# A graph layer on one core: 13 counted chunks per block instead of 12, packed at a pitch of 136 columns

### What does this kernel compute?

```python
h = jnp.maximum(_layernorm(x, axis=-1), 0.0)
degs = segment_sum(ones, dst, num_segments=N)
norm = jnp.maximum(degs, 1.0) ** (-0.5)
edge_in = jnp.concatenate([h[dst], h[src]], axis=-1)
msg = edge_in @ W.T + b
msg = (norm[src] * norm[dst])[:, None] * msg
x = x + segment_sum(msg, dst, num_segments=N)
```

### What does the change do?

A counted block has 13 chunks, a step 37: 24 gathered and 13 counted. The block's matrix A gets a pitch of 136 columns; the chunks' 14-column strips may reach into the last 8, and the matmul takes columns 0 to 127 alone. The two buffers of A now reach 784 words past the region EX of XE, and the work buffers behind them move by as much. A further check, that no real place lies at column 128 or beyond, joins the sum of checks. From REAL_CH = 1563 and CS = 12 it follows that S = (1563 - 12) // 37 = 41 and that 34 chunks are left over, in turns of 12, 12 and 10. The 6 builds of a step's second turn stand in slots 0, 2, 3, 5, 7, 8.

```diff
-    GP = 12
+    GP = 13
...
-    LAST_OFF = P - W14
+    PITCH = P + 8
+    LAST_OFF = PITCH - W14
...
-        return [(s + 1, q) for q in ((0, 1, 2, 3, 4, 5, 6), (7, 8, 9, 10, 11))[i]]
+        return [(s + 1, q) for q in ((0, 1, 2, 3, 4, 5, 6), (7, 8, 9, 10, 11, 12))[i]]
...
-        return {12: range(12), 7: (0, 1, 3, 5, 7, 8, 10), 5: (0, 2, 3, 5, 7), 0: ()}[len(BUILDS[r])]
+        return {13: (0, 0, 1, 2, 3, 4, 5, 6, 7, 8, 9, 10, 11), 7: (0, 1, 3, 5, 7, 8, 10), 6: (0, 2, 3, 5, 7, 8), 0: ()}[len(BUILDS[r])]
...
-        AW = HI * P // 2
-        A = [EX[:, i * AW:(i + 1) * AW].bitcast(bf16).rearrange("p (h c) -> p h c", c=P) for i in range(2)]
-        carve = [0]
+        AW = HI * PITCH // 2
+        A = [XE[:, i * AW:(i + 1) * AW].bitcast(bf16).rearrange("p (h c) -> p h c", c=PITCH) for i in range(2)]
+        carve = [2 * AW - XW]
...
+                act.wait_ge(act_step, 8)
+                A_.activation(w1, offs[:, :, GP:GP + 1], ACT.Relu, bias=limits[:, 4:5],
+                              accum_out=outside[:, 8:9]).then_inc(outside_ready, 1)
...
-                    V.memset(A[i][:, :, CLEAR:P], 0.0).then_inc(a_clear, 1)
+                    V.memset(A[i][:, :, CLEAR:PITCH], 0.0).then_inc(a_clear, 1)
...
-                        last = T.matmul(DENSE[s % 2][:, 0:3 * (D + 1)], A[s % 2][:, h, :], H3[:, h, 0:3 * (D + 1)],
+                        last = T.matmul(DENSE[s % 2][:, 0:3 * (D + 1)], A[s % 2][:, h, 0:P], H3[:, h, 0:3 * (D + 1)],
                                         start=(h == 0), stop=(h == HI - 1), skip_group_check=True)
```

More of the change, by code:

```diff
@@ L275, in gnn_layer @@
         a_first_i = sb("a_first_i", [P, 2], i32)
-        limits = sb("limits", [P, 4], f32)
-        outside = sb("outside", [P, 9], f32)
+        limits = sb("limits", [P, 5], f32)
+        outside = sb("outside", [P, 10], f32)
         flag = sb("flag", [1, 2], f32)
@@ L791, in check_places @@
                 act.wait_ge(act_step, 7)
-                A_.activation(w1, offs[:, :, GP - 1:GP], ACT.Relu, scale=-1.0, bias=limits[:, 3:4],
-                              accum_out=outside[:, 7:8]).then_inc(outside_ready, 1)
+                column(A_.activation(w1, offs[:, :, GP - 1:GP], ACT.Relu, scale=-1.0, bias=limits[:, 3:4],
+                                     accum_out=outside[:, 7:8]))
+                act.wait_ge(act_step, 8)
+                A_.activation(w1, offs[:, :, GP:GP + 1], ACT.Relu, bias=limits[:, 4:5],
+                              accum_out=outside[:, 8:9]).then_inc(outside_ready, 1)
             for u in range(NU + 1):
@@ L905, in _ @@
             V.memset(limits[:, 3:4], float(FIRST_OFF))
+            V.memset(limits[:, 4:5], -float(P))
             dve.wait_ge(consts, 5)
@@ L1027, in _ @@
                     dve.wait_ge(outside_ready, 1)
-                    link(V.tensor_reduce(outside[:, 8:9], outside[:, 0:8], AX.X, ALU.add))
+                    link(V.tensor_reduce(outside[:, 9:10], outside[:, 0:9], AX.X, ALU.add))
                     V.memset(rel2[P // 2:P, REAL_CH - 1:REAL_CH], FAR)
@@ L1326, in _ @@
                     pe.wait_ge(deg_ready, PAIRS)
-                    T.transpose(DEG[0:1, 0:P], outside[:, 8:9], ident[:, :]).then_inc(outside_turned, 1)
+                    T.transpose(DEG[0:1, 0:P], outside[:, 9:10], ident[:, :]).then_inc(outside_turned, 1)
             quick = flag_value(pe)
```

### What does the profiler show before the change?

The page is one execution under the profiler, slowest core; times in us unless marked ns, Lnnn a source line. Parts: engine busy times, 40 slices in busy tenths (PEclk is TensorE's granted clock), DMA queues, the critical chain, the costliest instruction groups (busy, mean ns, idle before and its releaser), DMA issues.

```text
span 1579.4 us, 27819 instructions
## 1 busy us (share of the span) xinstructions
PE 1394.0 (88%) x8258; PEld 808.7 (51%) x8258; DVE 905.5 (57%) x1957; ACT 859.4 (54%) x1726; POOL 1195.0 (76%) x1251
## 2 busy tenths in 40 slices
PE   6735479999999999999999999999999999999996
PEld 5524235555555555555555555555555555555553
DVE  7956646555556555555655565646555645565542
ACT  4427466555555655556565555555555565555640
POOL 7997277777777777777777777777777777777775
PEclk8867889999999999999999999999999999999998
DMA  8122923333333333333333333333333333333332
GB/s 209 46 56 67 252 70 94 87 94 88 90 89 98 87 93 92 92 93 90 89 97 87 92 89 96 87 92 88 95 90 91 91 90 92 94 93 92 92 87 74
DMA packets 131063, 149.43 MB, mean 95 GB/s; under 512 B 21868, under 2 KB 113964, under 8 KB 130718
## 3 DMA queue, kind: packets, MB, share of 16 engines
q0 software_dynamic: 50256, 104.06, 26.0%
q1 hardware_dynamic: 80656, 43.57, 10.4%
HBM read 124.99 MB, written 22.56 MB: 93 GB/s over the span
## 4 chain that ended last, share of the span: by engine, by line
PE 42%; POOL 30%; issue 12%; DMA 7%; DVE 6%; ACT 2%; ACTq 0%; SPq 0%; POOLq 0%; DVEq 0%
POOL XE L680 22%; PE bank L1417 22%; PE bank L1408 10%; PE bank L1397 6%; DMA XE<-table,srci 5%; POOL XE L598 5%; PE bank L1428 3%; DVE XE L1174 2%; DVE XE L1169 1%; DVE XE L1168 1%; DVE XE L1154 1%; DMA table<-HB 1%; ACT XE L841 1%; DVE XE L1170 1%; PE bank L1280 1%
## 5 line engine op out<-in xcount | busy, mean ns | idle before, releaser
L680 POOL DMA_INDIRECT XE<-table,srci x1047 | 1050.5, 1003 | 351.1 <-issue 293.2
L841 ACT CAST XE<-bank 128x462 f32 (+1 forms) x1548 | 769.0, 579 | 583.4 <-PE bank L1408 579.8
L1417 PE MATMUL bank<-HB,XE 128*128 128x387 bf16 x4214 | 862.3, 327 | 1.0 <-ACT XE L841 1.0
L1417 PEld LDWEIGHTS bank<-HB,XE 128*128 128x128 bf16 x4214 | 409.6, 97 | 286.2 <-ACT XE L841 1.3
L1154 DVE TENSOR_SCALAR XE<-XE,rel 128x1372 bf16<-128x1372 f16 x516 | 302.5, 593 | 275.7 <-PE bank L1408 273.3
L1408 PE MATMUL bank<-XE 128*128 128x462 bf16 (+1 forms) x1548 | 397.2, 358 | 23.7 <-DVE XE L1154 20.3
L1397 PE MATMUL bank<-XE 128*128 128x387 bf16 x1047 | 342.4, 327 | 74.1 <-DMA XE<-table,srci 36.3
L1408 PEld LDWEIGHTS bank<-XE 128*128 128x128 bf16 x1548 | 144.5, 97 | 168.9 <-DVE XE L1154 37.2
L1168 DVE COPY XE<-bank 128x129 f32<-128x129 f32 x131 | 37.8, 288 | 293.9 <-PE bank L1397 283.6
L1397 PEld LDWEIGHTS bank<-XE 128*128 128x128 bf16 x1047 | 101.2, 97 | 195.1 <-issue 84.1
L1139 DVE TENSOR_TENSOR XE<-bank,rel 128x1536 bf16<-128x1536 f32 x88 | 152.6, 1734 | 0.0
(11 more groups left out here) (155 smaller groups left out, 452.3 us busy)
## 6 DMA issues: line engine op xcount, KB each, us to landing
XE<-table,srci POOLq DMA_INDIRECT x1047
table<-HB SPq DMA_DIRECT2D x5, 1358.0 KB, 10.3
XE<-in_x SPq DMA_DIRECT2D x97, 64.0 KB
XE<-own_rows SPq DMA_DIRECT2D x97, 64.0 KB
out_nodes<-XE SPq DMA_DIRECT2D x97, 64.0 KB, 1.7
XE<-in_x SPq DMA_DIRECT2D x6, 896.0 KB, 11.1
own_rows<-XE SPq DMA_DIRECT2D x5, 896.0 KB, 4.7
table<-HB SPq DMA_DIRECT2D x1, 1455.0 KB, 14.6
```

The source lines that it names most:

```text
L680: pool.indirect_dma_start(G[:, n % SLOTS, :], None, table3[:, :], bass.IndirectOffsetOnAxis(ap=srci[:, c0 + j:c0 + j + 1], axis=0)).then_i ...
L841: A_.copy(A[s % 2][:, h0:h1, bass.ds(column, W14)], BUILD[i][:, 0:(h1 - h0) * W14].rearrange("p (h w) -> p h w", w=W14)).then_inc(counts_m ...
L1417: last = T.matmul(DENSE[s % 2][:, 0:3 * (D + 1)], A[s % 2][:, h, :], H3[:, h, 0:3 * (D + 1)], start=(h == 0), stop=(h == HI - 1), skip_gro ...
```

### How fast was the old version?

| what | value |
|---|---|
| median of the runs | 1576.02 us |
| profiled execution | 1581.23 us, span 1579.4 us, mean granted clock 0.968 |
| TensorE matmuls | 1394.0 us busy, 88% |
| GpSimd | 1195.0 us busy, 76% |
| VectorE | 905.5 us busy, 57% |
| ScalarE | 859.4 us busy, 54% |
| DMA | 149.43 MB moved |
| chain that ended last | PE 42%, POOL 30%, issue 12%, DMA 7%, DVE 6% |

### Faster or slower?

New time over old: 0.9933, so faster.

The change makes the kernel faster by 10 us: 1566.48 us (1565.52 to 1567.35, four runs) against 1576.33 us (1575.46 to 1580.11), ratio 0.9933 with a 95% interval of 0.9916 to 0.9950. The profiled executions took 1566.78 us (span 1565.0) and 1581.23 us (span 1579.4). That of before lies 5 us above its median, so the two traces differ by 4 to 5 us more than the medians do. The mean granted clock of TensorE fell from 0.968 to 0.954, but not where steps run: it is 1.00 in both from 800 to 1200 us. Nearly all of the difference lies in the chunks left over behind the steps, where it is 0.58 for 46 us after and 0.69 for 13 us before, and there the gathered matmuls wait for their transfers in any case.

What follows compares the result with a forecast made beforehand. The prediction took GpSimd's gathers to bound the kernel, with TensorE close behind. Terms of -22, -1.5, +4, +2 and about +1 us summed to -16.5 us, giving 1560 us, range 1548 to 1573.

Steps and rivals of the forecast that it cites:

- 17 gathers fewer are worth 22 us: GpSimd, whole run: 1047 gathers become 1030, each 1.308 us on the path, so -22 us.
- The new build fits into TensorE's 1.8 us of idle time per step, so GpSimd stays the limit: TensorE in each step: one chunk more built, 3 x 0.253 = 0.76 us, fits into 1.8 us idle.
- the 196 dropped matmuls are worth little: TensorE, matmuls on the counts: 4214 become 4018, worth little since TensorE isn't first; no size given.
- Stretching of gathers beside VectorE adds 4 us: GpSimd's gathers in the steps: stretching of 1.3 us per step grows a twelfth, 0.1 us x 41 = +4 us.
- A gather costs 1.308 us whatever TensorE does: GpSimd in the long stage: 329.6 / 252 = 1.308 us per gather, so 24 gathers make a step of 31.4 us.
- The start costs 3 us: Before the dense blocks: thirteenth build ahead of the first block +2 us, wider clearing and longer lists about +1 us.
- It ends slower if TensorE becomes the limit, at 32.3 us per step: Steps: eviction waits and new build eat 1.8 us; 41 x 0.8 = 33 us more, about 1592 us; chance slower 0.08.

### Why was the prediction right, and where a step of it was off?

The prediction was 1560 us with a range of 1548 to 1573; the measured time is 1566.48 us, on the forecast side and inside the range. The main cause of the gain is the one forecast: two steps fewer and 31 chunks more at the end make 17 gathers fewer for GpSimd, at 1.308 us each 22 us. Of these 10 us arrived. The rest was given back in two places: with the thirteenth build TensorE took over the pace of the steps, and GpSimd's first gather comes 4 us later.

The two traces show the account on GpSimd itself. Its gathers were busy 1050.5 us before and 1030.4 us after, 20.1 us less. Its pauses between them took 318.8 and 322.4 us: 17 fewer at 0.305 us, but 8.9 us of new waiting for a free slot of the ring, of which the kernel before has none. With the first gather 4.2 us later, the last one ended 12.4 us earlier, and the work behind it took 9.0 us instead of 11.0. That makes 14.4 us between the traces; the medians differ by 10, as the profiled run of before was 5 us above its median.

That the time came within 7 us of the forecast was in part luck. In the traces the steps grew by 11 us where 4 had been set down, and the start by 5 where it was 3; the end grew by only 32 us where 39 had been set down.

- **"17 gathers fewer are worth 22 us."** It holds in size. With the thirteenth build alone left out, and everything else of the change in place, the kernel took 1552.8 us, 0.984 of the kernel before or 25 us less, with steps of 31.25 us at GpSimd's pace and no wait for a slot. The 25 us are not the gathers alone: this kernel's steps are also 0.14 us shorter than those of before, and its first gather comes 4.5 us later. In the chunks left over the gathers are 1.25 us apart, as forecast. Against 31 x 1.25 = 39 us the end of the trace grew by 32 us; GpSimd went into them with 6 gathers in hand instead of 2, which is 5 of the 7 us.

- **"The new build fits into TensorE's 1.8 us of idle time per step, so GpSimd stays the limit."** This step failed, and it is the largest part of what is missing. The idle time was not free time: after the change, when TensorE sets the pace, it still stands idle 18.3 of 400 us (800 to 1200 us), 1.5 us per step. Those are waits that it has at any pace, above all for the one-hot matrices that VectorE writes and at the start of a turn of 12 gathered chunks. From the starts of the matmuls, 0.57 us per step of the kernel before can be read as waiting for transfers: by that much the gathered matmuls with only dense ones between them came later than the 0.82 us of a run without waits, and after the change they no longer do. The change brings 0.98 us: 0.58 us for the three matmuls of the new build, 0.24 us in which they wait for ScalarE's evictions of the build just before, and 0.16 us elsewhere in the step. Of the last, 0.12 us lie where the summed rows are placed by f32 matmuls, 16.2 of them per step instead of 15.0, as a block of 13 chunks reaches over more tiles. So 0.98 - 0.57 = 0.41 us show: the step grew from 31.42 to 31.83 us, GpSimd got 11 chunks ahead instead of 2 to 4 and was held by its ring. TensorE's share of the chain of work that ended last went from 42 to 71%. That TensorE leads is shown by taking work from it: the kernel after with 8 of the 98 dense matmuls of a block left out has 54 us less of TensorE's work and took 1552.4 us, 14 to 15 us less, the same as without the thirteenth build; there GpSimd's pace takes over. With it fell "the 196 dropped matmuls are worth little": once TensorE leads, its work counts, and its busy time fell from 1394.0 to 1382.2 us.

- **"Stretching of gathers beside VectorE adds 4 us."** The stretching did not grow: the mean gather took 1002 ns before and 1003 ns after. The +4 us stood in the sum where TensorE's new lead, put at nothing, should have stood. By the traces the steps lengthened by 41 x 0.27 = 11 us from the first dense matmul to the last; measured from a run of before at its median it would be up to 5 us more.

- **"A gather costs 1.308 us whatever TensorE does."** As a reason this was wrong, though the number served. With 8 of 98 dense matmuls left out of the kernel before, its time fell by 13 us, to 1563.3 us, and the mean gather from 1002 to 979 ns. A gather that no one-hot matrix of VectorE for a build (a `tensor_scalar`) overlaps takes 0.94 to 0.96 us. Each of 116 that began inside such an operation, at least 0.1 us after its start and with more than 0.13 us of it left, took longer by what was left of it less 0.125 us, within 0.011 us. TensorE's builds decide when those operations begin; that the shift of these alone makes the 13 us is argued from the 0.56 us per step that the stretching and the step both lost. The Trainium skill, "SBUF — State Buffer", section "Who interferes with whom", says that a VectorE `tensor_scalar` in a two-port mode and GpSimd contend for a shared port pair: whoever issues first has it for the whole instruction, and the other is blocked. The trace agrees in that the gather's end moves with the end of VectorE's operation; the mode and the port are not visible in it.

- **"The start costs 3 us."** It cost 5.1 us in the trace. The build ahead of the first dense block took 1.0 us of it (18.5 to 19.5 us from the first gathered to the first dense matmul) where 2 were forecast. The other 4.2 us are the later first gather, where 1 us had been set down for the lists and the clearing: in the four kernels with the change's lists it is issued at 202.0 to 203.5 us, in the four with those of before at 198.3 to 199.7 us. With the pitch and the wider clearing alone it is 199.7 us, so it is not the clearing. The first gather waits for the last store of the table, which starts at 188.2 us instead of 183.5, and the delay builds up in the chain ahead of it. GpSimd's first chain on the lists takes 0.9 us more (13 operations instead of 12, then 12 instead of 11), the stretch up to its second chain, in which ScalarE has one check more, 0.4 us, and the second chain, with 12 additions instead of 11 and an operation for each of 3 turns left over instead of 1, 1.7 us. Another 1.7 us lie ahead of all three and stay open, and the store itself was 0.5 us shorter.

- **"It ends slower if TensorE becomes the limit, at 32.3 us per step."** TensorE did become the limit, but at 31.83 us, 0.4 and not 0.8 us above the steps before. The wait for evictions that this warning named is 0.24 us: with the last build moved one gathered matmul later, so that it no longer follows another directly, the step fell to 31.63 us and the kernel took 1563.0 us, a ratio of 0.9887 against 0.9933. And a late TensorE is not late for good: the last step, which builds nothing, took 23.0 us instead of 29.7, out of the 11 gathers in hand.

The Trainium skill, "Perfetto Trace Analysis", section "Identifying the Most-Contended Engine", takes the busy share for GpSimd, and for TensorE not the busy share of the matmuls but MFU (how much of the peak its matmuls reach) and the busy share of the weight loads. Before the change the busy shares are 76% for GpSimd against 51% for the weight loads, and the trace agrees: GpSimd set the step, though the matmuls were busy 88%. After the change the shares are 75% and 51%, and yet TensorE sets the step, as the runs with less work for it show; here the measurement decides.

### What carries over to other kernels?

When two engines run in step through a ring, read the spare time of the second one from its waits for the first alone, not from all its idle time: here 0.57 of 1.8 us. The number of entries in hand tells who leads: 2 to 4 when GpSimd did, 11 when TensorE did for long. In these runs 0.36 us of work added to the second engine in each step was free, and of 0.98 us the 0.41 us beyond the spare time showed. Where the work stands counts too: one slot later, no longer right behind another build, the new build cost 0.59 instead of 0.82 us.

### What did the runs show of the hardware that was not expected?

- An indirect gather that GpSimd issues while VectorE is inside a `tensor_scalar` (128x1372, f16 to bf16, 0.57 us), at least 0.1 us after its start and with more than 0.13 us of it left, takes longer than 0.945 us by what is left of that operation less 0.125 us: in 116 of 116 cases of the kernel before within 0.011 us. It goes both ways: in the same kernel VectorE's operations that began 0.5 to 0.6 us into a gather took 0.70 us on the mean.
- Taking matmuls out of TensorE sped up GpSimd's gathers: mean gather 1002 to 979 ns, step 31.39 to 30.83 us, with the same gathers and the same work on VectorE.
- Matmuls that wait for an eviction between one another show no idle time: three in 0.92 us instead of 0.75, with an empty idle column. Only the distance of the starts before and behind them tells.
- With a pitch of 272 instead of 256 bytes in the weights' source and in the evictions' target no difference was seen: ratio 0.9989 (0.9976 to 1.0002).
